# Adding an attention output bias in the projection's accumulator instead of on the residual rows

## The diff under test

`cx` is no longer multiplied by the gate in the setup. It is cut into a high f16 row, placed in partition 0 of `cxr`, and the remainder times 2048, placed in partition 32. A matrix `sel`, zero but for row 0 (1.0) and row 32 (1/2048), times `cxr` gives the bias row in all 128 rows of the accumulator; one such matmul of 512 columns opens `bY` in each batch. GpSimd's two adds a batch and their semaphore go; `cx` and its high part now use space of `xn2`. TensorE waits once, in batch 0, for the row to be in place.

```diff
-        cx = sb("cx", [P, D], f32)
+        cxr, sel = sb("cxr", [P, D], f16), sb("sel", [P, P], f16)
+        cx, cxh = xn2[:, 0, :], xn2[:, 1, 0:D // 2].bitcast(f16)
...
                 if jj == 0:
                     wait(pe, "x1_done", bb)
+                    if isinstance(bb, int) and bb == 0:
+                        wait(pe, "cx_ready", 5)
+                    nc.tensor.matmul(bY[:, :], sel[:, :], cxr[:, :].unsqueeze(1).broadcast_to([P, T, D]), start=True, stop=False,
+                                     skip_group_check=True)
                 for c in range(2):
                     last = mm3(pe, bY[:, t * D:(t + 1) * D], oTh[:, jj % 2, c, :], oTl[:, jj % 2, c, :],
-                               woh[:, 2 * g + c, :], wol[:, 2 * g + c, :], jj == 0 and c == 0,
+                               woh[:, 2 * g + c, :], wol[:, 2 * g + c, :], False,
                                jj >= U - 2 and c == 1, check=False)
...
-            pe.wait_ge(s["zeroed"], 8)
+            pe.wait_ge(s["zeroed"], 12)
...
                 wait(dve, "wo_done", b * U)
-                wait(dve, "xc_done", b * T)
+                wait(dve, "xres_in", b * 16)
                 V.scalar_tensor_tensor(xres[:, :, :].rearrange("p t d -> p (t d)"), bY[:, :], tgx[:, 0:1],
                                        xres[:, :, :].rearrange("p t d -> p (t d)"), ALU.mult, ALU.add).then_inc(s["x1_done"], 1)
...
             V.tensor_tensor(cx[:, :], cx[:, :], bO[:, 0:D], ALU.add).then_inc(s["cx_ready"], 1)
             dve.wait_ge(s["cx_ready"], 1)
-            V.tensor_scalar(cx[:, :], cx[:, :], tgx[:, 0:1], None, ALU.mult).then_inc(s["cx_ready"], 1)
+            V.tensor_copy(cxh[:, :], cx[:, :]).then_inc(s["cx_ready"], 1)
+            dve.wait_ge(s["cx_ready"], 2)
+            V.tensor_tensor(cx[:, :], cx[:, :], cxh[:, :], ALU.subtract).then_inc(s["cx_ready"], 1)
+            dve.wait_ge(s["zeroed"], 12)
+            V.tensor_copy(cxr[0:1, :], cxh[0:1, :]).then_inc(s["cx_ready"], 1)
+            dve.wait_ge(s["cx_ready"], 3)
+            V.tensor_scalar(cxr[32:33, :], cx[32:33, :], 2048.0, None, ALU.mult).then_inc(s["cx_ready"], 1)
...
-            if j == 2 and has(b - 1):
-
-                wait(pool, "xres_in", b * 16)
-                for t in range(T):
-                    Q.tensor_tensor(xres[:, t, :], xres[:, t, :], cx[:, :], ALU.add).then_inc(s["xc_done"], 1)
...
+            Q.memset(sel[:, :], 0.0).then_inc(s["zeroed"], 1)
+            Q.memset(cxr[:, :], 0.0).then_inc(s["zeroed"], 1)
+            pool.wait_ge(s["zeroed"], 10)
+            Q.memset(sel[0:1, :], 1.0).then_inc(s["zeroed"], 1)
+            Q.memset(sel[32:33, :], 2.0 ** -11).then_inc(s["zeroed"], 1)
+            pool.wait_ge(s["zeroed"], 12)
...
-            pool.wait_ge(s["cx_ready"], 2)
```

More of the change, by code:

```diff
@@ L152, in flamingo @@
                  "scores_done max_done exp_done pT_done pT_hi pT_lo pv_done rcp_done norm_done "
-                 "oT_done oT_hi oT_lo wo_done xc_done x1_done "
+                 "oT_done oT_hi oT_lo wo_done x1_done "
                  "norms_set route1 route2 edelta wsplit wsplit_hi "
```

## The computation

```python
# attention; out is (16, 256, 1024), Wo (1024, 256), bo (256)
    q_in = _layer_norm(query_sequences, ln_g, ln_b)
    k_in = _layer_norm(key_sequences, ln_g, ln_b)
    v_in = _layer_norm(value_sequences, ln_g, ln_b)
...
    scores = jnp.where(valid[:, None, None, :], scores, -jnp.inf)
    attn = jax.nn.softmax(scores, axis=-1)
    out = jnp.einsum('bhqk,bhkd->bhqd', attn, v)
    out = out.transpose(0, 2, 1, 3).reshape(b, sq, N_HEADS * D_V)
    return out @ Wo + bo
...
    x = x + jnp.tanh(g_xattn[0]) * _L0_xattn_ref(_layernorm(x, axis=-1), ctx_1024, ctx_1024, _lenS2, ...)
    x = x + jnp.tanh(g_ffn[0]) * _L0_ffn_ref(_layernorm(x, axis=-1), ...)
```

## The kernel as it stood

| | |
|---|---|
| time, median of 3 runs | 952.99 us (949.99 to 953.58) |
| the profiled execution | 951.34 us, its span 949.4 us |
| busy over the span | PE 864.8 us (91%), DVE 661.7 (70%), ACT 593.6 (63%), POOL 632.7 (67%) |
| busy in 230 to 530 us (attention) | PE 285.38, DVE 275.03, ACT 238.63, POOL 225.54 |
| busy in 610 to 650 us (between the parts) | PE 16.71, DVE 13.51, ACT 8.61, POOL 16.02 |
| busy in 650 to 950 us (experts) | PE 284.19, DVE 116.75, ACT 127.76, POOL 194.47 |
| mean granted TensorE clock | 0.973 |

### One profiled run, no edit

One profiled execution on the slowest core, in us unless ns is written; L12 is line 12 of the kernel. 1 busy time (PEld: TensorE's weight loads), 2 busy tenths in 40 slices (PEclk: granted clock), 3 DMA queues, 4 the chain that ended last, 5 costly groups with the idle time before them and its releaser, 6 DMA issues. The chain is left out here.

```text
span 949.4 us, 27002 instructions
## 1 busy us (share of the span) xinstructions
PE 864.8 (91%) x8022; PEld 660.0 (70%) x8023; DVE 661.7 (70%) x1751; ACT 593.6 (63%) x1655; POOL 632.7 (67%) x622
## 2 busy tenths in 40 slices
PE   6899998999999999999999998629999999999994
PEld 6678887778778778778778776515666666656653
DVE  4678899898898898998898998634443443444441
ACT  4477877778878878878877876404444444444441
POOL 2646667678678777778768765543666666676654
PEclk9899999999999999999999999859999999999997
DMA  7203222213213222222221221115779778797895
GB/s 234 67 22 79 70 54 65 74 37 86 65 42 85 62 51 75 62 62 64 62 79 47 65 71 29 46 34 101 127 132 123 123 128 126 120 129 128 121 120 73
DMA packets 169467, 79.28 MB, mean 83 GB/s; under 512 B 129674, under 2 KB 162146, under 8 KB 169410
## 3 DMA queue, kind: packets, MB, share of 16 engines
q1 hardware_dynamic: 153730, 59.87, 27.7%
q0 software_dynamic: 15680, 18.69, 13.6%
HBM read 36.57 MB, written 18.29 MB: 58 GB/s over the span
## 5 line engine op out<-in xcount | busy, mean ns | idle before, releaser
L629 ACT ACTIVATE e<-bank,nmx 128x77 f32<-128x77 f32 x512 | 124.0, 326 | 87.8 <-DVE nmx L785 87.1
L1171 POOL DMA_INDIRECT out_dram<-wql,pair x71 | 113.9, 1605 | 65.9 <-issue 50.1
L1131 POOL TENSOR_TENSOR ql<-qp,qh 128x512 bf16<-128x512 f32 x64 | 78.9, 1234 | 70.7 <-ACT qh L666 69.9
L1119 POOL TENSOR_TENSOR qt<-qs,cst 128x512 f32<-128x512 f32 x64 | 83.2, 1300 | 52.9 <-ACT qs L704 41.2
L791 DVE TENSOR_TENSOR pTl<-bank,pTh 77x512 bf16<-77x512 f32 x128 | 86.9, 679 | 25.7 <-ACT pTh L621 25.6
L1159 POOL DMA_INDIRECT wkh<-xn_rows,pair x71 | 73.9, 1041 | 36.6 <-issue 20.1
L621 ACT ACTIVATE pTh<-bank 77x512 f16<-77x512 f32 x128 | 76.2, 595 | 19.6 <-PE bank L443 17.9
L443 PE MATMUL bank<-cst,e 128*77 128x128 f32 x512 | 78.0, 275 | 2.1 <-ACT e L629 2.1
L390 PE MATMUL bank<-woh,oTh 128*128 128x256 f16 x256 | 69.9, 273 | 8.8 <-DVE xres L833 8.5
L390 PE MATMUL bank<-kbd,qh 128*128 128x308 f16 x256 | 76.1, 297 | 2.0 <-DMA kbd<-kst 2.0
L1151 POOL DMA_INDIRECT pair_list<-rec,adr x64 | 65.9, 1029 | 15.9 <-issue 11.2
(11 more groups left out here) (219 smaller groups left out, 3066.0 us busy)
## 6 DMA issues: line engine op xcount, KB each, us to landing
stage<-in_L_ffn_w_kernel_dram SPq DMA_DIRECT2D x32, 256.0 KB
kbd<-kst SPq DMA_DIRECT2D x128, 38.5 KB
xin<-in_x_dram SPq DMA_DIRECT2D x16, 256.0 KB
stage<-in_L_ffn_wo_kernel_dram SPq DMA_DIRECT2D x16, 256.0 KB
xres<-in_x_dram SPq DMA_DIRECT2D x16, 256.0 KB
out_dram<-xres SPq DMA_DIRECT2D x16, 256.0 KB, 2.2
xn_rows<-xn SPq DMA_DIRECT2D x16, 256.0 KB, 2.2
cin<-in_ctx_dram SPq DMA_DIRECT2D x16, 77.0 KB
```

The source lines that it names most:

```text
L629: last = nc.scalar.activation(e[:, j % 2, cols], bS[j % 2][:, cols], ACT.Exp, bias=nmx[:, j % 2, h:h + 1])
L1119: Q.tensor_tensor(qt2[:, :, :], qs[:, ::-1, :], sines, ALU.mult).then_inc(s["qt2_done"], 1)
L1131: Q.tensor_tensor(ql[:, g, :, :], qp[:, :, :], qh[:, g, :, :], ALU.subtract).then_inc(s["q_ready"], 1)
L1171: Q.indirect_dma_start(out, bass.IndirectOffsetOnAxis(pair[:, kk, 0:1], 0), yw[:, kk % 4, :], None, compute_op=ALU.add).then_inc(s[f"scatt ...
```

## A guess before measuring

TensorE sets the attention part's pace (285 of 300 us busy), VectorE close behind (275). 953.0 + 3.5 (matmuls) - 2.4 (VectorE) + 0.5 (setup) = 954.6 us, partly hidden: 953.8 us, 80% range 948 to 959 us.

## On the chip

The kernel needs nearly the same time, 0.21% more.

The changed kernel takes 953.1 us (949.55 to 957.88, 22 runs) against 951.19 us (949.12 to 953.58, 22 runs) for the kernel before: the ratio is 1.0021, 95% interval [1.0013, 1.003], so 1.2 to 2.9 us slower. The profiled execution took 952.57 us with a span of 950.6 us and a mean granted clock of 0.975.

The account below looks back on a forecast made before the run.

Parts of the forecast that it names:

- the sum: Whole kernel: 953.0 + 3.5 - 2.4 + 0.5 = 954.6 us, put at 953.8 us because part of the 3.5 us is hidden.
- nobody waits for the adds: Attention part: no engine waits for GpSimd's add on the residual rows, so most of its 23.7 us becomes GpSimd idle time.
- bound on the faster side: Attention part: GpSimd, 1.5 us a batch earlier, shortens TensorE's waits by 0.7 us a batch, giving 945 us; faster by over 0.5%: 0.18.
- 16 matmuls of 0.22 us cost 3.5 us: TensorE, attention: 512-column matmuls add 3.5 us over 16 batches; the residual-update wait before them can't hide it, only later slack.
- 0.3 us a batch is freed on VectorE: Attention part: a VectorE add no longer overlaps GpSimd's pair, freeing at most 4.8 us; half, 2.4 us, is counted.
- the setup costs 0.5 us: Setup: three more VectorE operations, about 0.4 us each, against one of 1.32 us that goes; 0.5 us added.

## Looking back

### Why the prediction was right on the time and wrong on its parts

The time came out where the sum put it (953.8 us forecast, 953.1 measured), but by luck. The forecast added 0.8 us to a kernel before of 953.0 us; measured over more runs, the change added 1.9 us to 951.2 us. And two terms of the sum were wrong, a loss that was not there and a loss that was not seen. With the adds taken out and no matmul put in, the kernel took 964.25 us, 1.0129 of the one before; no term of the sum stands for that, and none says that the kernel with the matmul comes out at 1.0021.

**The main cause of the 1.9 us is the place in time of a DMA that the diff never mentions.** GpSimd issues four small stores of routing records a batch. Its two adds on the residual rows, 1.88 us long in the timeline, stood between the second last and the last of them. With the adds gone the last store goes out 1.8 us sooner (299.77 instead of 301.57 us), among the four DMAs that copy the keys into `kbd`, and TensorE's scores wait for those copies, 15.0 us in 12 batches where there was no such wait. With the changed kernel's last record store put one step later, these waits were gone and it took 950.49 us, ratio 0.9972 [0.9959, 0.9984] to the kernel before instead of 1.0021 [1.0013, 1.003]. With that store moved ahead of the adds in the kernel before, and no matmul, the waits came too, 17.5 us.

**That nobody waits for the adds, and that most of their 23.7 us turns into idle time: right on the waits, wrong as a conclusion.** The trace showed no engine that waited for the adds. But they had an effect without being waited for: they delayed what stood behind them in GpSimd's queue. The list of waits can't show that. The prediction's bound on the faster side even let GpSimd "hand its later products over sooner", and did not ask which of them would collide with something.

**That 16 matmuls of 0.22 us cost 3.5 us, of which 0.8 us is hidden: the size is right, the place wrong.** The matmul behind it starts 0.22 us later. With the matmul added and GpSimd kept as busy as before, the steady spacing of the batches was 35.08 to 35.14 us (35.09 before) and the ratio 1.0004 [0.9988, 1.002]. With no adds and the store late, the matmul made 0.9972 out of 0.9967 (intervals overlap), with a mean spacing of 34.93 against 34.91 us. The spacing is set by the engines' waits for each other, not by TensorE's work alone: TensorE waited for VectorE and ScalarE in each batch before (0.5 us for the residual update, 0.5 for VectorE's attention output `o`, 0.6 for ScalarE's query products `qs`). The wait for `o` fell from 0.54 to 0.43 us with the matmul in; which slack took the other 0.11 us the rows do not show. The prediction said that the wait directly before the matmul could not hide it, and that was right; that only a small part would hide was the error, since slack behind an operation hides it just as well, and the rows of those later waits were there to read.

**That 0.3 us a batch is freed on VectorE, worth 2.4 us in all: the right mechanism, and nearly its size.** The add that took 0.97 us beside GpSimd's took 0.68 us without it. With the adds out and the store late the spacing was 34.93 instead of 35.09 us, 0.16 us a batch, and the kernel 0.9972 or, without the matmul, 0.9967 of the one before: 2.7 to 3.1 us. The Trainium skill, "SBUF — State Buffer", section "SBUF: two separate sides", says that VectorE and GpSimd share one pair of ports by an exclusive lock, which an operation of VectorE with two SBUF inputs takes too. The trace agrees in that the operation, with two SBUF inputs, lost its extra 0.29 us when the GpSimd adds went, and the next paragraph has a stronger case.

**The same overlap accounts for the slowest kernel.** With the last record store moved ahead of the adds the kernel before took 976.24 us, ratio 1.025, 2.0 us more in each steady batch. The adds ran later there, straight before a product of GpSimd, and an operation of VectorE on only 128x2 numbers that started among them took 2.47 us instead of 0.18 us: it ended within 0.03 us of GpSimd's product. Less the 0.29 us that the add got back, this makes the 2.0 us and leaves next to nothing for the waits for `kbd`; it is worked out from the rows, not measured apart. The prediction's mechanism, VectorE held beside GpSimd, can cost far more than the 0.3 us a batch that it stood for.

**That the setup costs 0.5 us: none is seen.** The three operations that were added on VectorE took 0.43, 0.21 and 0.28 us, and one of 1.31 us stands in place of one of 1.32 us. VectorE was 1.2 us later at 60 us, and the first residual update started at 92.86 instead of 92.92 us.

**Why 15 us of waits cost under 5 us.** In a steady batch of the changed kernel the wait for `kbd` (1.14 us) lets VectorE catch up, so that the later waits shrink: 1.66 us of waits a batch before, 1.14 + 0.33 = 1.47 us in that batch of the changed kernel. The spacing there is 34.9 to 35.2 us, little above the 34.93 us without such waits. The visible loss is in one batch: after its wait of 1.88 us the granted clock was 0.50 to 0.56 (1.2 GHz instead of 2.4 GHz) from 377 to 380 us, and this batch took 37.06 us. In the kernel without adds and matmul, waits up to 4.1 us came with three such falls in the steady part (spacings 37.17 to 39.10 us), and it took 964.25 us, 1.0129 of the kernel before. That the clock follows what TensorE did before is also in the Trainium skill, "TensorE: Matmul & The Clock Gate", section "What's actually happening": a gate passes a share of the clock pulses, set by how busy TensorE has recently been. The trace agrees as far as its two levels and the order, idle time first, then the fall, go; one earlier wait of 1.82 us was not followed by a fall, so the length of a wait alone does not tell. How often it happened in the 22 timed runs can't be read, but their wider spread (949.55 to 957.88 against 949.12 to 953.58 us) fits it, and so does their mean granted clock: 0.971 to 0.974 in the three slowest, 0.975 to 0.978 in the four fastest.

**What stays open.** Why a record store among the copies makes their completion late is not shown. The bytes are not late: in the changed kernel with the loads of the next x and context issued one step later, no packet moved from 301.0 to 303.6 us and TensorE was held until 303.64 us. Moving these loads halved the waits (7.7 us) and gave 950.23 us, ratio 0.9986 [0.9974, 0.9999], so they share the blame. The Trainium skill, "DMA: Bandwidth & Descriptors", section "Latency and other measured facts", says that the round trip of the receipt from the target memory dominates a DMA's fixed cost, and none of these runs shows a receipt. It is also open why the waits were longer, and the falls of the clock three instead of one, without the bias matmul (22.0 against 15.0 us, 964.25 against 953.1 us): this is the part of the outcome that was luck.

### What to carry to other kernels

Before work is removed from an engine "that nobody waits for", list what stands behind it in that engine's queue, its DMAs above all, and ask what they will run into when they go out earlier; a wait list does not show a delay that does good. When a DMA is moved ahead of other work on GpSimd, that work moves too: look which operation of VectorE it then meets. Cost an added operation on the busiest engine against all the waits of one period, not only the one in front of it. When a change seems to cost a few tenths of a per cent, measure its parts apart: here a saving of 0.3% and a loss of 0.5% lay under the 0.2%, and moving one store by one step turned the changed kernel into a faster one.

### What the runs showed of the hardware

- One store of 128 small records (32 packets), issued under 2 us earlier among other DMAs, went with 15.0 us of waits of TensorE in 12 batches where a late store had none, and with 0.5% of the time (ratio 1.0021 against 0.9972).
- An operation of VectorE on 128x2 numbers took 0.16 us with GpSimd's adds gone, 0.18 us where it started in the second of them, and 2.47 us where it started in the adds and GpSimd ran them and a product on end; it ended within 0.03 us of the last.
- DMA completion can trail its last packet by 2.6 us and more: no packet from 301.0 us on, TensorE released at 303.64 us.
- A fall of the granted clock can cost more than the wait ahead of it: the batch with the wait of 1.88 us and the fall took 37.06 us, the steady batches with waits of 0.73 to 1.62 us and no fall 34.9 to 35.25 us.
